# Order of the early x tiles, and a sum of the tanh chunks on VectorE, in a routed attention block

### What does this kernel compute?

```python
xn = _layernorm(x)                                   # (8, 1024, 512), eps 1e-5
# attention
q, k, v = xn @ Wq.T, xn @ Wk.T, xn @ Wv.T            # (512, 512) weights
s = softmax(q @ k.T / sqrt(512)) @ v
# router and experts
scores = relu(xn @ W1 + b1) @ W2 + b2                # W1 (512, 256), W2 (256, 16)
gate = sigmoid(tanh(xn @ Wg1 + bg1) @ Wg2 + bg2)     # Wg1 (512, 256), Wg2 (256, 1)
top = argmax(softmax(scores * gate))
g = silu(xn * expert_scales[top] + expert_biases[top])
out = x + s * g
```

### Which lines change?

Transfers: the early tiles 2 and 3 of x are issued ahead of the last rows (step 3) of Wq and Wk. VectorE takes the moments of all four early tiles before it applies any of them, and splits the last rows of Wq after the first turned tile; GpSimd makes the lo part of the last rows of Wk after the four tiles have been normalised. TensorE turns tiles 0 and 1 ahead of the hi-hi products of the last step, and tiles 2 and 3 right behind them; the hi-lo products of step 2 go back into step 2. ScalarE takes the split of tiles 2 and 3 one W1 chunk earlier.

Tanh chunks: with GATE = 2, chunk 2 is multiplied by its column of Wg2 on VectorE, chunk 3 is multiplied by its own and added; only the sum is split and multiplied with w2s, whose third slice now holds a 1 in column 16. So each half has three pairs of `w2_products` in place of four, the last of them one unit later. The moments of the later x tiles, the reading of the logits and the start of GpSimd's work on Wv shift with this. A unit of kind h now frees its PSUM bank when ScalarE has read it.

```diff
--- before.py
+++ after.py
@@ -60,6 +60,8 @@
     for u, (kind, _, _) in enumerate(units):
         ranks = {"h": h_rank, "s": s_rank}.get(kind, yv_rank)
         ranks[u] = len(ranks) + 1
+    GATE = HC // 2
+    split_rank = {u: units[u][1] * (GATE + 1) + min(units[u][2], GATE) + 1 for u in h_rank if units[u][2] != GATE}
     last_h = [HC - 1, HC + KC + HC - 1]
     first_s = [u for u, (kind, n, c) in enumerate(units) if kind == "s" and c == 0]
     first_v = first_s[0] + NT
@@ -99,7 +101,7 @@
             hs = [sb(f"h_{p}", [P, 2, BANK], F32R, dies) for p in ("hi", "lo")]
         rows = sb("rows", [P, GS, 2 * D], F32)
         with ExitStack() as dies:
-            w2s = sb("w2s", [P, HC, P], F32R, dies)
+            w2s = sb("w2s", [P, HC // 2 + 1, P], F32R, dies)
         most = sb("most", [P, BANK], F32)
         most_wide = sb("most_wide", [P, TH, P], F32)
         w2raw = sb("w2raw", [P, HC, LO], F32)
@@ -189,6 +191,7 @@
 
         unit_full = sem("unit_full")
         act_done = sem("act_done")
+        gate_sum = sem("gate_sum")
         h_hi = sem("h_hi")
         h_lo = sem("h_lo")
         yv_hi = sem("yv_hi")
@@ -248,9 +251,9 @@
             load_qk(2)
             load_x(0, slice(0, 1))
             load_x(1, slice(1, 2))
-            load_qk(3)
             load_x(2, slice(2, 3))
             load_x(3, slice(3, 4))
+            load_qk(3)
             for c in range(HC):
                 sp.dma_start(w1g_raw[:, c], W1g_in[c]).then_inc(w1g_loaded[c], 16)
             sp.dma_start(bcol[:], hidden_bias).then_inc(bias_loaded, 16)
@@ -306,9 +309,9 @@
             wk_lo_part(1)
             wk_lo_part(2)
             invert_std(0)
-            wk_lo_part(3)
             invert_std(1)
             pool.wait_ge(normed, TH)
+            wk_lo_part(3)
             for c in range(HC):
                 pool.wait_ge(w1_hi, c + 1)
                 pool.tensor_tensor(w1g[1][:, c], w1g_raw[:, c], w1g[0][:, c].bitcast(F32),
@@ -316,7 +319,7 @@
             invert_std(2)
             invert_std(3)
 
-            pool.wait_ge(h_lo, HC)
+            pool.wait_ge(h_lo, GATE + 1)
             pool.wait_ge(normed, NT)
             pool.wait_ge(wv_loaded, 16)
             pool.tensor_copy(wvT[0][:], wv_raw[:]).then_inc(wv_hi, 1)
@@ -374,12 +377,19 @@
                 act.wait_ge(unit_full, u + 1)
                 if kind == "h":
                     r = h_rank[u]
-                    if r > 2:
-                        act.wait_ge(h_lo, r - 2)
+                    freed = n * (GATE + 1) + max(c - 1, 0)
+                    if freed:
+                        act.wait_ge(h_lo, freed)
                     act.activation(h[:, (r - 1) % 2, :], src, ACT.Relu if c < HC // 2 else ACT.Tanh,
                                    bias=bcol[:, c:c + 1]).then_inc(act_done, 1)
+                    if c == GATE:
+                        return
+                    if c == HC - 1:
+                        act.wait_ge(gate_sum, 2 * n + 2)
+                        split_hi(hs[0][:, (split_rank[u] - 1) % 2, :], h[:, 0, :], h_hi)
+                        return
                     act.wait_ge(act_done, r)
-                    split_hi(hs[0][:, (r - 1) % 2, :], h[:, (r - 1) % 2, :], h_hi)
+                    split_hi(hs[0][:, (split_rank[u] - 1) % 2, :], h[:, (r - 1) % 2, :], h_hi)
                 elif kind == "y":
                     split_hi(yT[0][:, c, n * BANK:(n + 1) * BANK], src, yv_hi)
                 elif kind == "s":
@@ -420,7 +430,7 @@
             xt_hi_part(0)
             xt_hi_part(1)
             for c in range(HC):
-                if c == 2:
+                if c == 1:
                     xt_hi_part(2)
                     xt_hi_part(3)
                 act.wait_ge(w1g_loaded[c], 16)
@@ -492,8 +502,19 @@
                 src = ps[:, UNIT_BANKS[u % 4], :]
                 if kind == "h":
                     r = h_rank[u]
-                    dve.wait_ge(h_hi, r)
-                    split_lo(hs[1][:, (r - 1) % 2, :], h[:, (r - 1) % 2, :], hs[0][:, (r - 1) % 2, :], h_lo)
+                    if c == GATE:
+                        dve.wait_ge(act_done, r)
+                        dve.tensor_scalar(h[:, 0, :], h[:, 0, :], w2raw[:, c, E:E + 1], None,
+                                          ALU.mult).then_inc(gate_sum, 1)
+                        return
+                    if c == HC - 1:
+                        dve.wait_ge(act_done, r)
+                        dve.wait_ge(gate_sum, 2 * n + 1)
+                        dve.scalar_tensor_tensor(out=h[:, 0, :], in0=h[:, 1, :], scalar=w2raw[:, c, E:E + 1],
+                                                 in1=h[:, 0, :], op0=ALU.mult, op1=ALU.add).then_inc(gate_sum, 1)
+                    slot, src_slot = (split_rank[u] - 1) % 2, 0 if c == HC - 1 else (r - 1) % 2
+                    dve.wait_ge(h_hi, split_rank[u])
+                    split_lo(hs[1][:, slot, :], h[:, src_slot, :], hs[0][:, slot, :], h_lo)
                     return
                 if kind == "s":
                     softmax_max(n, c)
@@ -634,22 +655,22 @@
             wq_lo_part(1)
             wq_lo_part(2)
             moments(0)
+            moments(1)
             apply_norm(0)
-            moments(1)
+            apply_norm(1)
+            xt_lo_part(0)
             wq_lo_part(3)
-            apply_norm(1)
-            for t in range(TH):
+            for t in range(1, TH):
                 xt_lo_part(t)
             for v in range(KC):
                 dve.wait_ge(a_hi, v + 1)
                 split_lo(A[1][:, v, :], ps[:, v, :], A[0][:, v, :], a_lo)
             dve.wait_ge(w2_loaded, (1 + HC // 2) * 16)
             dve.wait_ge(w2_split, 1)
-            dve.tensor_copy(w2s[:, :, 0:LO], w2raw[:]).then_inc(w2_split, 1)
+            dve.tensor_copy(w2s[:, 0:GATE, 0:LO], w2raw[:, 0:GATE, :]).then_inc(w2_split, 1)
             dve.wait_ge(w2_split, 2)
-            split_lo(w2s[:, :, LO:2 * LO], w2raw[:], w2s[:, :, 0:LO], w2_split)
-
-            moments(2)
+            split_lo(w2s[:, 0:GATE, LO:2 * LO], w2raw[:, 0:GATE, :], w2s[:, 0:GATE, 0:LO], w2_split)
+            dve.memset(w2s[:, GATE, E:E + 1].bitcast(F32), 1.0).then_inc(w2_split, 1)
 
             for u in range(U):
                 unit(u)
@@ -660,9 +681,11 @@
                     if c + 2 < NT:
                         shift(0, c + 2)
                 if u == 0:
+                    moments(2)
+                if u == 1:
                     moments(3)
                     apply_norm(2)
-                if u == 1:
+                if u == 2:
                     apply_norm(3)
                 if u == 4:
                     xt_lo_part(4)
@@ -671,7 +694,7 @@
                     xt_lo_part(6)
                     xt_lo_part(7)
                 for half in range(NH):
-                    if u == last_h[half] + 1:
+                    if u == last_h[half] + 2:
                         turn_logits(half)
                 if u == last_h[1] + 3:
                     route_scores()
@@ -753,27 +776,23 @@
 
 
             for k in range(KC):
+                if k == KC - 1:
+                    turn_x(0)
+                    turn_x(1)
                 if k:
                     pe.wait_ge(qk_hi, 2 * k + 2)
                 a_products(k, 0, 0)
                 if k == KC - 1:
-                    turn_x(0)
-                    turn_x(1)
-                    pe.wait_ge(k_lo, k)
-                    a_products(k - 1, 0, 1)
+                    turn_x(2)
+                    turn_x(3)
                 pe.wait_ge(q_lo, k + 1)
                 a_products(k, 1, 0)
-                if k < KC - 2:
-                    pe.wait_ge(k_lo, k + 1)
-                    a_products(k, 0, 1)
-            turn_x(2)
-            turn_x(3)
-            pe.wait_ge(k_lo, KC)
-            a_products(KC - 1, 0, 1, last=True)
+                pe.wait_ge(k_lo, k + 1)
+                a_products(k, 0, 1, last=(k == KC - 1))
 
             def unit_read(u):
                 if u in h_rank:
-                    pe.wait_ge(h_lo, h_rank[u])
+                    pe.wait_ge(act_done, h_rank[u])
                 elif u in s_rank:
                     pe.wait_ge(st_copied, s_rank[u])
                 else:
@@ -784,10 +803,11 @@
                 r = h_rank[u]
                 half, c = units[u][1], units[u][2]
                 if r == 1:
-                    pe.wait_ge(w2_split, 3)
-                pe.wait_ge(h_lo, r)
+                    pe.wait_ge(w2_split, 4)
+                pe.wait_ge(h_lo, split_rank[u])
                 for part in range(2):
-                    mm = pe.matmul(ps[:, ROUTER_BANKS[half], :], w2s[:, c, :], hs[part][:, (r - 1) % 2, :],
+                    mm = pe.matmul(ps[:, ROUTER_BANKS[half], :], w2s[:, min(c, GATE), :],
+                                   hs[part][:, (split_rank[u] - 1) % 2, :],
                                    start=(c == 0 and part == 0), stop=(c == HC - 1 and part == 1))
                 if c == HC - 1:
                     mm.then_inc(r_full, 1)
```

(4 more changed lines are left out.)

### What did one profiled run look like?

The page is one execution under the profiler, slowest core; times in us unless marked ns, Lnnn a source line. Parts: engine busy times, 40 slices in busy tenths (PEclk is TensorE's granted clock), DMA queues, the critical chain, the costliest instruction groups (busy, mean ns, idle before and its releaser), DMA issues.

```text
span 187.4 us, 2173 instructions; the slowest of 8 cores (186.1 to 187.4 us)
## 1 busy us (share of the span) xinstructions
PE 179.1 (96%) x828; PEld 147.1 (79%) x828; DVE 118.2 (63%) x218; ACT 68.8 (37%) x116; POOL 51.7 (28%) x43
## 2 busy tenths in 40 slices
PE   6697899999999999999999999999999999999993
PEld 6474587888888888888887888888888888888892
DVE  2468798267221456527876888999542999951251
ACT  4335654334153321223433766754220595000000
POOL 1275743093000000261420356510000199300000
PEclk9999999999999999999999999999999999999999
DMA  6898910000000000049991000391000101021111
GB/s 171 210 322 263 322 66 0 0 0 0 3 0 2 0 0 0 3 186 181 218 250 60 3 0 0 70 321 56 5 0 0 56 0 58 3 112 56 56 56 56
DMA packets 7466, 14.84 MB, mean 79 GB/s; under 512 B 1440, under 2 KB 1952, under 8 KB 7328
## 3 DMA queue, kind: packets, MB, share of 16 engines
q1 hardware_dynamic: 6160, 10.25, 17.4%
q0 software_dynamic: 1152, 4.19, 9.0%
q10 hardware_dynamic: 144, 0.26, 0.4%
HBM read 12.61 MB, written 2.10 MB: 78 GB/s over the span
## 4 chain that ended last, share of the span: by engine, by line
PE 86%; DVE 5%; DMA 4%; SPq 1%; POOL 1%; issue 0%
PE ps L719 58%; PE ps L830 23%; DMA xn<-x 4%; PE ps L790 2%; DVE xn L481 2%; DVE st L470 1%; DVE xnT_lo L459 1%; POOL rstd L303 1%; PE ps L731 1%; PE ps L805 1%; SPq L240 1%; PE ps L798 0%; PE ps L812 0%; SPq L239 0%; DVE xn L612 0%
## 5 line engine op out<-in xcount | busy, mean ns | idle before, releaser
L830 PE MATMUL ps<-V_hi,PT_hi 128*128 128x512 f32 (+1 forms) x72 | 26.6, 370 | 0.0
L830 PE MATMUL ps<-V_hi,PT_lo 128*128 128x512 f32 (+1 forms) x72 | 26.4, 366 | 0.0
L830 PE MATMUL ps<-V_lo,PT_hi 128*128 128x512 f32 (+1 forms) x72 | 26.3, 366 | 0.0
L719 PE MATMUL ps<-yT_hi,xnT_hi 128*128 128x512 f32 x64 | 25.0, 391 | 0.0
L719 PE MATMUL ps<-yT_hi,xnT_lo 128*128 128x512 f32 x64 | 24.9, 389 | 0.0
L719 PE MATMUL ps<-yT_lo,xnT_hi 128*128 128x512 f32 x64 | 24.9, 389 | 0.0
L343 POOL TENSOR_TENSOR total<-total,st_keys 128x512 f32<-128x512 f32 x12 | 18.4, 1533 | 8.5 <-ACT st_keys L406 7.6
L330 POOL DMA_INDIRECT rows<-expert_table,expert x8 | 8.6, 1080 | 43.4 <-DVE expert L555 34.6
L391 ACT ACTIVATE st_keys<-ps 128x512 f32<-128x512 f32 x16 | 9.6, 600 | 26.3 <-PE ps L719 26.3
L459 DVE TENSOR_TENSOR PT_lo<-st_keys,PT_hi 128x512 fp32r<-128x512 f32 x16 | 18.7, 1184 | 0.0
L612 DVE SCALAR_TENSOR_TENSOR xn<-ps,rden,xn 128x512 f32<-128x512 f32 (+1 forms) x9 | 6.2, 688 | 14.6 <-PE ps L830 14.6
(11 more groups left out here) (105 smaller groups left out, 354.2 us busy)
## 6 DMA issues: line engine op xcount, KB each, us to landing
xres<-x SPq DMA_DIRECT2D x1, 2048.0 KB, 11.2
out<-xres SPq DMA_DIRECT2D x7, 256.0 KB, 2.0
xn<-x SPq DMA_DIRECT2D x4, 256.0 KB, 8.3
w1g_raw<-W1g SPq DMA_DIRECT2D x4, 256.0 KB, 8.6
xn<-x SPq DMA_DIRECT2D x1, 1024.0 KB, 11.4
wv_raw<-WvT SPq DMA_DIRECT2D x1, 1024.0 KB, 11.2
wq_raw<-Wq SPq DMA_DIRECT2D x3, 256.0 KB, 6.6
wk_raw<-Wk SPq DMA_DIRECT2D x3, 256.0 KB, 6.8
```

Of the source, the lines that this page charges most:

```text
L719: mm = pe.matmul(dst, stat(a, k), mov(m, k), start=(k == 0 and s == 0), stop=(k == KC - 1 and s == 2))
L830: mm = pe.matmul(dst, PT[n][a][:, c, first:first + P], V[m][:, c, cols], start=(c == 0 and s == 0), stop=(c == NT - 1 and s == 2))
```

### How fast was the old version?

| what | value |
|---|---|
| median of 3 runs | 189.25 us (188.98 to 189.93) |
| the profiled execution, its own time | 189.23 us |
| its span (slowest of 8 cores; cores 186.1 to 187.4) | 187.4 us |
| TensorE (PE) busy | 179.1 us, 96% |
| VectorE (DVE), ScalarE (ACT), GpSimd (POOL) busy | 118.2, 68.8, 51.7 us |
| all waits of TensorE over the span | 5.1 us (1.5, 1.4, 1.2, 0.8, 0.2), all ahead of the first unit |
| granted clock of TensorE, 0 to 14.64, 14.64 to 22.65, 22.65 to 47.00 us | 1.00, 1.00, 1.00 |
| TensorE busy from 22.65 to 47.00 us | 24.34 of 24.35 us |
| DMA in the first 26 us | 6.34 MB, 244 GB/s on average |
| ScalarE begins to split the last rows of Wk (they have just landed) | 13.96 us |
| first unit begins on TensorE | 22.65 us |

### Did it help?

New time over old: 0.9845, so faster.

The changed kernel took 186.67 us (median of 6 runs, 186.34 to 187.49) against 189.33 us for the kernel before beside it. The ratio is 0.9845, 95% interval 0.9812 to 0.9878: 1.2 to 1.9% faster. In the profiled executions the span of the slowest core went from 187.4 to 184.7 us, and the eight cores now lie between 184.0 and 184.7 us.

What follows compares the result with a forecast made beforehand. The prediction took TensorE, which never waits from 22.65 us on, as the bound: 189.25 - 2.0 (head) - 0.9 (tanh sum) = 186.35 us, with 0.15 us allowed for waits. It forecast 186.5 us, 8 times in 10 between 185.7 and 187.7 us.

Steps and rivals of the forecast that it cites:

- All waits of TensorE lie in the head: From 22.65 us on TensorE never waits, so each microsecond of earlier first unit and each product removed should reach the end.
- small waits: Allowance of 0.15 us added to the summed time of 186.35 us.
- The head would give 2.0 us: Head: remaining lo products and splits end near 20.7 us in the new order, about 2.0 us gained.
- The forecast start of 20.7 us: End of the head: the remaining lo products and splits were to end near 20.7 us.
- How the head gains: Head: second moments fill the wait for the power, ending near 15.4 us; TensorE turns both pairs around the hi-hi products.
- GpSimd's subtraction beside the first normalisation: Head: first pair normalised in 1.98 us beside GpSimd's Wk subtraction, against 1.00 us for the second; the new order avoids this.
- What ends the head: Head: the remaining lo products and splits end near 20.7 us.
- Wk's last rows: Head: they land some 1.6 us later, near 15.5 us, still in time.
- The tanh sum would give 0.9 us: Tanh chunks: two pairs of w2 products fall away, four times 0.23 us, 0.9 us gained.
- The way to no gain: Head: late tiles 2 and 3 and pushed-back GpSimd subtractions make it give nothing or lose up to 1.5 us; time 189.8 us.

### Why was the prediction right in its sum, and where a term was off?

The main cause: TensorE is never idle for long after its first unit, so the kernel ends earlier by what the first unit starts earlier and by what is taken from TensorE's own work. The new order in the head alone, without the tanh sum, made the kernel 1.55 us faster (1.1 to 2.0); the tanh sum alone 1.0 us (0.6 to 1.4). Together that is 2.6 us, and the whole change measured 189.33 to 186.67 us, 2.7 us. In the traces, the first unit starts at 20.52 instead of 21.68 us in the median of the cores, and the rest of the span is 163.70 instead of 164.87 us.

**All waits of TensorE lie in the head, so savings reach the end.** The prediction said so, and it held on seven cores of eight; it allowed 0.15 us for small waits. The eighth had one of 0.4 us, and it was the slowest core. The chain of work on that core (start, duration, what):

```profile
78.16 10.31 DMA rows<-expert_table,expert
...
92.35 0.68 DVE xn L587
93.04 0.61 DVE most L597
93.65 0.04 issue
93.69 0.66 PE ps L818 x4
```

The rows of the third gather landed 10.3 us after their issue; the running maximum stood behind their use in VectorE's queue, and TensorE behind the maximum. The gathers began 3.4 us earlier than on the profiled core before (75.01 against 78.45 us), but the third was used only 2.0 us earlier (88.49 against 90.53 us). Why its rows landed late on this core is open.

**The head would give 2.0 us.** This is the term that was off in size, though the time alone cannot show it, as the interval of the head's 1.55 us reaches 2.0 us. The forecast was for the start of the first unit, and that start came 1.16 us earlier in the median of the two profiled executions. Over the cores of all timed executions the median span fell by 1.75 us with the new head alone (186.8 to 185.05 us), of which 0.24 us lies behind the start, so the start is worth an estimated 1.5 us. The forecast of 2.0 us was set against 22.65 us, the start on the profiled, slowest core. The other seven cores of that same execution started at 21.27 to 21.95 us. With the same old head and the tanh sum, the latest core started at 22.13 us. The page of a profile shows the slowest core, and in a stage that waits for transfers that can be a core whose transfers came late.

The forecast start of 20.7 us came near (20.52 us) by two misses that cancel. The first normalisation was to begin at about 15.4 us, from the landing on that late core, and began at 14.43 us on the slowest core (14.37 us in the median). From the end of the normalisations to the first unit the forecast has 3.2 us, and it took 3.96 us, 0.59 us of which is the wait for Wq's last split told below.

**How the head gains.** The prediction said that the second pair's moments fill VectorE's wait for the power of the first, and that the tiles are then turned around the hi-hi products. This is what the trace shows: moments done at 14.5 us, all tiles normalised by 16.56 us instead of 20.20 us. From the start of the first normalisation to the first unit it is 6.06 us in the median of the cores, where the kernel before has 8.22 us; against that, the first normalisation begins 0.7 us later (14.37 against 13.69 us), as it now stands behind the second moments. No part carries the gain alone. With the transfers put back in the changed kernel, the whole of the head's gain went (ratio 0.9941 against 0.9946 for the tanh sum alone), since VectorE waits for tiles 2 and 3 with the first pair's normalisation standing behind them. With VectorE's order put back, that stretch was 7.58 us and the second pair was normalised only at 17.80 us; the slowest core lost 1.5 us, the median core of all timed executions 0.65 us. With GpSimd's order put back, the cores at full clock were 1.8 us longer, since the second power waited behind a subtraction that waited for Wk. With only the transfers changed, the kernel before was 0.9% slower (ratio 1.0093).

**GpSimd's subtraction beside the first normalisation costs 1 us.** The prediction counted the pair's 1.98 us against 1.00 us as part of what is gained. The slowing is real, and it reached the first unit, on some cores. Five of the eight cores before had it, and there the stretch from the start of the normalisation to the first unit was 8.22 to 8.33 us; on the three without it 7.25, 7.83 and 7.95 us, the two longer ones with other waits in between. The core with 7.25 us, in the kernel before (VectorE, then TensorE):

```profile
14.02 1.00 DVE L481 TENSOR_SCALAR xn<-xn,mv,rstd 128x512 f32<-128x512 f32 x2 [0.84 <-POOL rstd L303]
...
21.27 0.50 PE L719 MATMUL ps<-xnT_hi,w1g_hi 128*128 128x512 f32 x1 [0.81 <-DVE xnT_lo L459]
```

No run removes the slowing alone: with only the transfers changed all eight cores normalised the first pair in 1.0 us, but there the first unit hung on products that waited for Wk's late rows. And in the changed kernel the same subtraction slows another instruction. GpSimd, VectorE and TensorE, from their timelines after:

```profile
16.64 1.29 POOL L299 TENSOR_TENSOR Wk_lo<-wk_raw,Wk_hi 128x512 fp32r<-128x512 f32 x1 [1.12 <-DVE xn L491]
...
17.08 1.39 DVE L469 TENSOR_TENSOR Wq_lo<-wq_raw,Wq_hi 128x512 fp32r<-128x512 f32 x1
...
18.53 1.21 PE L767 MATMUL ps<-Wk_hi,Wq_lo 128*128 128x512 f32 x4 [0.59 <-DVE Wq_lo L469]
```

Beside it VectorE's split of Wq's last rows took 1.39 us (17.08 to 18.47 us) instead of the 0.69 us that it takes alone, and TensorE waited 0.59 us for it. It took 1.38 to 1.40 us on four cores, and on the others, where it began later, 0.68 to 1.06 us. The Trainium skill, page "SBUF — State Buffer", section "SBUF: two separate sides", says that VectorE and GpSimd share a pair of ports that one of them holds for a whole instruction while the other is fully blocked, among others when VectorE has two SBUF inputs and GpSimd reads SBUF. The trace agrees: GpSimd's subtraction took its usual 1.29 us, until 17.93 us, and VectorE's ended 0.54 us behind it. On all seven cores where the two overlapped it ended 0.54 to 0.56 us behind GpSimd's, whenever it had begun.

**What ends the head.** The prediction had the lo products and the splits end together near 20.7 us. It was the products: the last split ended at 20.26 us, and TensorE ran the eight lo products from 18.53 us to 20.52 us. What now stands ahead of these products on four cores (waits of 0.44 to 0.59 us) is Wq's last split, pushed back by one tile's split and by GpSimd; on the other four TensorE did not wait for it. Wk's last rows were in time, as forecast: on no core did TensorE wait long for their hi part.

**The tanh sum would give 0.9 us.** Right: the kernel with the sum alone was 1.0 us faster (0.6 to 1.4), and what follows the first unit's start was 0.83 us shorter in its trace, four products at 0.23 us being 0.91 us. VectorE's two new operations took 0.48 and 0.75 us in the first half, and no core shows a wait of TensorE from them.

**A term that was left out.** With the head alone changed, what follows the start of the first unit was 0.24 us shorter than before (164.64 against 164.87 us). Before, the first product of the first unit was followed after 0.34 us by the second, instead of 0.24 us, as TensorE had just waited, and the first router product began 0.39 us after the product ahead of it instead of 0.23 us: VectorE had the moments of tiles 4 and 5 ahead of that chunk's lo part. Both are gone: 0.10 + 0.16 = 0.26 us. This makes up part of what the start of the first unit gave less than forecast.

**The way to no gain** that the prediction named (tiles landing late and holding the first pair back; GpSimd's late subtractions holding the products back) did not come: VectorE began the moments of the last early tile at 13.87 us at the latest of all cores. It is what came when the old transfers were put under the new order of work (14.6 us or later on every core).

### What carries over to other kernels?

A reorder that spans queues is one change: the landing order of the transfers, the engine that uses them first and the engine that turns them have to move together: here the new transfers alone lost 0.9%, and the change without one of its parts lost 1.5 to 1.8 us of its gain. Read the size of a change in a stage that waits for transfers from all cores, not from the slowest one's page, and from more than one execution: two profiled ones gave 1.4 us for the new head on the median core, all timed ones 1.75 us. A gap on TensorE can cost more than itself: behind one of 1.81 us the work up to the first unit took 1.6 us longer, at a lower clock.

### What did the runs show of the hardware?

In the kernel before with only the new transfers, TensorE waited 1.5 to 3.5 us for Wk's last rows on five of the eight cores. On three of these, with gaps of 1.81, 1.96 and 3.48 us, the granted clock fell behind the gap to its lower level, 1.2 GHz (0.50 over 5.28 us on the core with 3.48 us; four products of 512 columns took 2.07 us instead of 1.2 us). On the two others, with gaps of 1.54 and 2.30 us, it stayed at 2.4 GHz. From the end of the gap to the first unit it was 7.98, 7.99 and 9.07 us on the first three, and 6.36 or 6.37 us on the two others. So the length of a gap alone does not tell what it costs: behind that of 2.30 us the clock stayed, and behind that of 1.81 us it did not. The Trainium skill, page "TensorE: Matmul & The Clock Gate", section "What's actually happening", says that the clock is set by how busy the engine was recently, in windows that run freely and do not begin anew when a kernel starts. The differing cores agree with that, and no run here shows a window itself. Of its 78 cores in the timed executions with a mean clock above 0.97, 37 lay at or below 0.995, with a median span of 189.1 us, against 187.1 us for the other 41; the changed kernel had none of 48, and the kernel before 8 of 280. The clock is thus no part of the measured gain, but it is most of what the new transfers alone lost: the 41 others are only 0.4 us above the median core of the kernel before beside them (186.7 us).
